# First transfers issued from two queues, three small ones packed into one, and the exp table loaded first

### What does this kernel compute?

```python
def _weight_quant(w):
    scale = 1.0 / jnp.clip(jnp.mean(jnp.abs(w)), 1e-05, None)
    q = jnp.clip(jnp.round(w * scale), -1.0, 1.0) / scale
    return w + jax.lax.stop_gradient(q - w)
...
    h = _rmsnorm(x, qkv_norm_w, eps)
    qkv = h @ _weight_quant(qkv_w).T
...
    x = x + _L0_attn_a_ref(_layernorm(x, axis=-1), ...)
    x = x + _L0_ffn_ref(_layernorm(x, axis=-1), ...)
    x = x + _L0_attn_b_ref(_layernorm(x, axis=-1), ...)
    x = x + _L0_ffn_ref(_layernorm(x, axis=-1), ...)
```

### What does the change do?

SyncE issued all loads. Now ScalarE issues six of them at the start of its list: the second half of wqkv, x blocks 0 and 1 to 2, and the three fold weights (bdiag, wq, wk). SyncE keeps the rest, and in its list the output projection's weight (wproj) now stands ahead of x blocks 3 to 7. The identity matrix, the small table and the qkv norm row, three transfers of 64, 19.5 and 128 KB, become one of 128 x 423 values with one semaphore; the norm row is no longer spread over the partitions by the transfer, but lies in HBM once for each. The constants and the rest of the rows move to the front of their arrays and are loaded whole. ScalarE loads the exp table ahead of its first activation and no longer between the first and the second. The order of the computing steps on the other engines is as before.

```diff
+F_ID, F_QKVN, F_END = (39, 167, 423)
...
+        first = sb("first", [P, F_END])
+        sm = first[:, 0:S_END]
+        ident = first[:, F_ID:F_ID + P]
+        norm_row = first[:, F_QKVN:F_QKVN + D]
...
         @block.sync
         def _(sp):
-            for k in range(KH):
-                sp.dma_start(wqkv_f[:, k, :], wqkv[:, k, :]).then_inc((ld_wqkv0, ld_wqkv1)[k], 16)
-            sp.dma_start(xs[:, 0, :], x_t[:, 0, :]).then_inc(ld_x0, 16)
-            sp.dma_start(ident, cst[:, C_ID:C_ID + P]).then_inc(ld_id, 16)
-            sp.dma_start(sm[:], small).then_inc(ld_sm, 16)
-            sp.dma_start(rw[:, 0:R_B1], rows[:, 0:R_B1].to_broadcast([P, R_B1])).then_inc(ld_norms, 16)
-            sp.dma_start(c[:, C_DIFF:C_END], cst[:, C_DIFF:C_END]).then_inc(ld_c, 16)
-            sp.dma_start(xs[:, 1:3, :], x_t[:, 1:3, :]).then_inc(ld_x1, 16)
+            sp.dma_start(wqkv_f[:, 0, :], wqkv[:, 0, :]).then_inc(ld_wqkv0, 16)
+            sp.dma_start(first[:], small).then_inc(ld_first, 16)
+            sp.dma_start(c[:], cst).then_inc(ld_c, 16)
+            sp.dma_start(wproj_f[:], wproj).then_inc(ld_wproj, 16)
             sp.dma_start(xs[:, 3:NT, :], x_t[:, 3:NT, :]).then_inc(ld_x, 16)
-            sp.dma_start(wproj_f[:], wproj).then_inc(ld_wproj, 16)
-            for to, w in ((bd, bdiag), (wq_n, wq), (wk_n, wk)):
-                sp.dma_start(to[:], w).then_inc(ld_fold, 16)
             for g in range(GROUPS):
                 sp.dma_start(last_row[g], wlast[:, group(g)].to_broadcast([P, 512])).then_inc(ld_last, 16)
             for k in range(KH):
                 sp.dma_start(we_f[:, k, :], wexp[:, k, :]).then_inc((ld_e0, ld_e1)[k], 16)
-            sp.dma_start(rw[:, R_B1:R_END], rows[:, R_B1:R_END].to_broadcast([P, R_END - R_B1])).then_inc(ld_rows, 16)
+            sp.dma_start(rw[:], rows.to_broadcast([P, R_END])).then_inc(ld_rows, 16)
...
         @block.scalar
         def _(act):
+            act.dma_start(wqkv_f[:, 1, :], wqkv[:, 1, :]).then_inc(ld_wqkv1, 16)
+            act.dma_start(xs[:, 0, :], x_t[:, 0, :]).then_inc(ld_x0, 16)
+            act.dma_start(xs[:, 1:3, :], x_t[:, 1:3, :]).then_inc(ld_x1, 16)
+            for to, w in ((bd, bdiag), (wq_n, wq), (wk_n, wk)):
+                act.dma_start(to[:], w).then_inc(ld_fold, 16)
...
+            exp_table()
             scaled_weights(1)
-            exp_table()
             scaled_weights(2)
```

More of the change, by code:

```diff
@@ L31 @@
 ROUND = 1.5 * 2.0 ** 23
-C_ID, C_DIFF, C_TT, C_CAUSAL, C_BLOCK, C_IOTA, C_EVEN, C_ODD, C_REV, C_VALID, C_SIGN, C_END = (
-    0, 128, 256, 384, 512, 640, 648, 649, 650, 651, 659, 661)
+C_DIFF, C_TT, C_CAUSAL, C_BLOCK, C_IOTA, C_EVEN, C_ODD, C_REV, C_VALID, C_SIGN, C_END = (
+    0, 128, 256, 384, 512, 520, 521, 522, 523, 531, 533)
 S_DECAY, S_HNORM, S_ROUTER, S_S, S_NORM, S_PROJN, S_END = 0, 2, 3, 19, 35, 37, 39
-R_QKVN, R_B1, R_B2, R_OUTB, R_RLAST, R_END = (
-    0, 256, 768, 1280, 1536, 1544)
+F_ID, F_QKVN, F_END = (39, 167, 423)
+R_B1, R_B2, R_OUTB, R_RLAST, R_END = (
+    0, 512, 1024, 1280, 1288)
 W_Q1, W_K1, W_Q2, W_K2, W_V = (D * i for i in range(5))
@@ L69, in build @@
         c = sb("c", [P, C_END])
-        sm = sb("sm", [P, S_END])
+        first = sb("first", [P, F_END])
+        sm = first[:, 0:S_END]
+        ident = first[:, F_ID:F_ID + P]
+        norm_row = first[:, F_QKVN:F_QKVN + D]
         rw = sb("rw", [P, R_END])
@@ L171, in build @@
                     kT[:, n].rearrange("p e k t -> p (e k t)") for n in LAST_ROW_AT]
-        ld_c, ld_sm, ld_rows, ld_x0, ld_x, ld_norms = (
-            sem("ld_c"), sem("ld_sm"), sem("ld_rows"), sem("ld_x0"), sem("ld_x"), sem("ld_norms"))
+        ld_c, ld_first, ld_rows, ld_x0, ld_x = (
+            sem("ld_c"), sem("ld_first"), sem("ld_rows"), sem("ld_x0"), sem("ld_x"))
         ld_wqkv0, ld_wqkv1, ld_wproj, ld_fold, ld_b, ld_e0, ld_e1, ld_last, ld_wout = (
@@ L196, in build @@
         b_xr = sem("b_xr")
-        ld_id = sem("ld_id")
         ld_x1 = sem("ld_x1")
@@ L222, in build @@
             sem("b_inter"), sem("b_sq"), sem("b_red"), sem("b_sum"), sem("b_root"), sem("b_inv"), sem("b_newton"))
-        ident = c[:, C_ID:C_ID + P]
         causal = c[:, C_CAUSAL:C_CAUSAL + P]
@@ L377, in norm_weights @@
             def norm_weights():
-                pool.wait_ge(ld_sm, 16)
+                pool.wait_ge(ld_first, 16)
                 pool.tensor_tensor(norm2[:], sm[:, S_NORM:S_NORM + KH], sm[:, S_PROJN:S_PROJN + KH],
@@ L492, in token_decays @@
                 act.wait_ge(ld_c, 16)
-                act.wait_ge(ld_sm, 16)
+                act.wait_ge(ld_first, 16)
                 act.activation(lam_k[:], sm[:, S_S:S_S + HEADS], ACT.Exp, scale=c[:, C_REV:C_REV + 1])
@@ L879, in turn_h @@
                 if n == 0:
-                    pe.wait_ge(ld_id, 16)
+                    pe.wait_ge(ld_first, 16)
                 since(pe, p_hn, n + 1)
@@ L1484, in centred @@
                 if n == 0:
-                    dve.wait_ge(ld_norms, 16)
+                    dve.wait_ge(ld_first, 16)
                 since(dve, p_mv, n + 1)
@@ L1488, in centred @@
                 dve.scalar_tensor_tensor(out=hn[:, n % 2], in0=xs[:, n, :], scalar=mv_a[:, n, 0:1],
-                                         in1=rw[:, R_QKVN:R_QKVN + D], op0=ALU.subtract, op1=ALU.mult).then_inc(p_hn, 1)
+                                         in1=norm_row, op0=ALU.subtract, op1=ALU.mult).then_inc(p_hn, 1)
             def lo_h(n):
@@ L2162, in constants @@
     a = np.zeros((P, C_END), np.float32)
-    a[:, C_ID:C_ID + P] = p == t
     a[:, C_CAUSAL:C_CAUSAL + P] = p <= t
@@ L2181 @@
     A, B, F = "L0_attn_a_", "L0_attn_b_", "L0_ffn_"
-    small = np.zeros((P, S_END), np.float32)
+    small = np.zeros((P, F_END), np.float32)
+    small[:, F_ID:F_ID + P] = np.arange(P)[:, None] == np.arange(P)[None, :]
+    small[:, F_QKVN:F_QKVN + D] = a[A + "qkv_norm_w"]
     small[:, S_DECAY:S_DECAY + KH] = np.repeat(a[A + "s"], DH).reshape(KH, P).T
@@ L2190 @@
     rows = np.concatenate([
-        a[A + "qkv_norm_w"],
         np.tile(a[B + "fq1_b"], HEADS), np.tile(a[B + "fk1_b"], HEADS),
```

### What did one profiled run look like?

The page is one execution under the profiler, slowest core; times in us unless marked ns, Lnnn a source line. Parts: engine busy times, 40 slices in busy tenths (PEclk is TensorE's granted clock), DMA queues, the critical chain, the costliest instruction groups (busy, mean ns, idle before and its releaser), DMA issues.

```text
span 179.7 us, 4327 instructions; the slowest of 8 cores (176.8 to 179.7 us)
## 1 busy us (share of the span) xinstructions
PE 170.3 (95%) x1540; PEld 149.2 (83%) x1540; DVE 143.4 (80%) x413; ACT 86.7 (48%) x216; POOL 62.3 (35%) x95
## 2 busy tenths in 40 slices
PE   7998996799899999999999999999999999999994
PEld 7997994598788988988989888889898877897784
DVE  0788976978999898999898989897876986835472
ACT  2298799636756355565153244233442525232240
POOL 5003459939882323340161246143321331101000
PEclk9999999659999999999999999999999999999999
DMA  5899996000000000000000000000000000000000
GB/s 173 162 300 305 297 329 208 10 0 4 0 5 0 0 2 4 0 0 4 4 2 2 4 0 0 4 0 0 5 0 0 0 0 4 0 4 2 0 0 29
DMA packets 4116, 8.36 MB, mean 47 GB/s; under 512 B 512, under 2 KB 1920, under 8 KB 3840
## 3 DMA queue, kind: packets, MB, share of 16 engines
q1 hardware_dynamic: 4096, 8.10, 15.2%
HBM read 7.96 MB, written 0.13 MB: 45 GB/s over the span
## 4 chain that ended last, share of the span: by engine, by line
PE 76%; DMA 5%; DVE 4%; SPq 4%; ACT 4%; issue 4%; POOL 1%; DVEq 0%; POOLq 0%; ACTq 0%
PE EX L1091 26%; PE KB L1160 7%; DMA wk_n<-in_wk 5%; PE EX L937 4%; PE TT L1137 3%; PE TT L957 3%; PE GB L1213 3%; PE TT L1013 3%; PE GB L898 2%; PE S L853 2%; PE TT L946 2%; SPq L278 2%; PE TT L981 2%; PE TT L1029 1%; PE TT L1102 1%
## 5 line engine op out<-in xcount | busy, mean ns | idle before, releaser
L1654 DVE SCALAR_TENSOR_TENSOR wout_f<-hb,gates,wout_f 128x256 f32<-128x256 f32 x56 | 28.0, 501 | 2.7 <-issue 0.3
L610 ACT ACTIVATE hb<-EX 128x512 f32<-128x512 f32 x35 | 20.4, 594 | 17.9 <-PE EX L1091 17.0
L1091 PE MATMUL EX<-we_hi,x_hi 128*128 128x512 f32 x68 | 22.2, 408 | 0.0
L1091 PE MATMUL EX<-we_lo,x_hi 128*128 128x512 f32 x68 | 21.4, 395 | 0.0
L1091 PE MATMUL EX<-we_hi,x_lo 128*128 128x512 f32 x68 | 21.3, 395 | 0.0
L1091 PEld LDWEIGHTS EX<-we_hi,x_lo 128*128 128x128 f32 x68 | 12.8, 188 | 3.1
L1091 PEld LDWEIGHTS EX<-we_lo,x_hi 128*128 128x128 f32 x68 | 12.8, 188 | 3.0
L341 POOL TENSOR_TENSOR rs_f<-mv_f,mhalf 128x1 f32<-128x1 f32 x9 | 5.0, 551 | 23.9 <-DVE mv_f L1565 23.9
L1091 PEld LDWEIGHTS EX<-we_hi,x_hi 128*128 128x128 f32 x68 | 11.2, 189 | 1.1
L337 POOL TENSOR_TENSOR r2m<-u,mhalf 128x1 f32<-128x1 f32 x8 | 5.6, 703 | 18.5 <-DVE u L1518 18.5
L840 PE MATMUL S<-ones 128*128 128x128 f32 x72 | 11.0, 320 | 1.0 <-POOL mhalf L294 1.0
(11 more groups left out here) (316 smaller groups left out, 491.5 us busy)
## 6 DMA issues: line engine op xcount, KB each, us to landing
we_f<-in_wexp SPq DMA_DIRECT2D x2, 1024.0 KB, 13.2
wqkv_f<-in_wqkv SPq DMA_DIRECT2D x2, 384.0 KB, 3.7
rw<-in_rows SPq DMA_DIRECT2D x1, 644.0 KB, 16.3
xs<-in_x SPq DMA_DIRECT2D x1, 640.0 KB, 9.7
sbd<-in_wlast SPq DMA_DIRECT2D x2, 256.0 KB, 7.1
kT<-in_wlast SPq DMA_DIRECT2D x2, 256.0 KB, 8.7
c<-in_cst SPq DMA_DIRECT2D x1, 266.5 KB, 6.6
xs<-in_x SPq DMA_DIRECT2D x1, 256.0 KB, 7.2
```

Of the source, the lines that this page charges most:

```text
L610: act.activation(hb[:, g, :], EX[:, g % 2, :], ACT.Gelu_apprx_tanh).then_inc(f_gelu, 1)
L1091: last = pe.matmul(EX[:, g % 2, :], h[:, P * k:P * k + P], w[:, k, group(g)], start=(k == 0 and i == 0), stop=(k == KH - 1 and i == 2))
L1654: dve.scalar_tensor_tensor(out=acc[:, e % 2, :], in0=h, scalar=gates[:, e:e + 1], in1=acc[:, (e + 1) % 2, :], op0=ALU.mult, op1=ALU.add).t ...
```

### How long did it take before?

| what | value |
|---|---|
| median of 3 runs | 181.91 us (180.8 to 182.25) |
| the profiled execution's own time | 181.53 us |
| its span (slowest core, number 3) | 179.7 us (the cores: 176.8 to 179.7) |
| TensorE busy | 170.3 us, 95% of the span |
| VectorE busy | 143.4 us, 80% |
| ScalarE busy | 86.7 us, 48% |
| read from HBM | 7.96 MB |
| the share of all 16 DMA engines' time in the main queue | 15.2% |

### What was expected?

The change acts only on the first 20 us, where the chain of waits runs through the transfer of wk; behind them TensorE is nine tenths busy. -0.7 - 0.3 - 0.1 + 0.5 = -0.6 us gives 181.3 us, range 179.6 to 183.3.

### Did it help?

New time over old: 1.034, so slower.

| | before | after |
|---|---|---|
| time, median | 181.36 us (179.59 to 182.25, 4 runs) | 187.16 us (186.96 to 187.89, 4 runs) |
| profiled execution | 181.53 us | 187.08 us |
| spans of the eight cores | 176.8 to 179.7 us | 181.1 to 185.3 us |
| TensorE busy in the slowest core | 170.3 us | 171.7 us |

The change makes the kernel slower: the ratio after to before is 1.034, with a 95% interval of 1.0251 to 1.0429. In the two profiled executions no core after the change is as fast as the slowest of before.

The account below looks back on a forecast made before the run.

Parts of the forecast that it names:

- the wait for x: VectorE's 0.94 us wait for x blocks 3 to 7 shrinks as three small transfers become one: 0.3 us gained.
- the strongest way to the other side: Sharing with fold weights brings x blocks 3 to 7 about 3 us later, 1 us hidden in the fold's wait: 183.9 us.
- The late start: Both wqkv halves land together near 4.8 us, both reductions follow: 0.3 to 0.7 us later, counted as 0.5 us lost.
- The gain from wk: wk, sixth on ScalarE's queue, lands before 17.6 us; TensorE's 0.80 us idle before the first fold goes: about 0.7 us gained.
- The exp table: Its 1.28 us load leaves the gap between two scalings on ScalarE; VectorE had no idle there: 0.1 us gained at most.

### Why was the prediction wrong?

The prediction was 181.3 us, 0.6 us below the 181.91 us then known of the kernel before, with a range of 179.6 to 183.3 us and a time within 1% of before as the likeliest (0.6; slower by over 1% had 0.18). Measured were 187.16 us against 181.36 us, a ratio of 1.034 (1.0251 to 1.0429).

**The main cause: three fold weights of 256 KB each, moved from behind x to a second queue, take near half of the DMA engines' time away from the loads that are needed first.** From 9 to 15 us SyncE's and ScalarE's queues of one core had 48.5 and 47.2% of that time (38 to 48% for ScalarE's over the eight cores), and SyncE's queue moved 0.80 MB, against 1.50 MB with the folds put back and 1.84 MB before. In the mean of the cores x blocks 3 to 7 landed at 18.5 instead of 13.8 us. VectorE waited 2.8 to 5.0 us for them instead of at most 0.9 us, and the absolute sums of wproj, which stand behind their statistics in VectorE's list, started at 19.16 instead of 14.89 us. With the three transfers alone put back behind x the sums started at 16.56 us and the kernel took 182.54 us, 1.0111 of the 180.64 us that the kernel before took beside it.

**How the loss is made up.** With a full clock a core ended 162.2 to 162.7 us behind the start of those sums, before and after the change, so the 4.3 us by which they came late are 4.3 of the 5.7 us by which the mean span of the cores grew (177.7 to 183.4 us). 2.6 us of them went with the folds put back, another 1.0 us with all loads on SyncE (the split of the first loads, and wproj ahead of x), and 0.7 us stayed with the packing and the early table load. The 1.4 us that are left fall on the six cores whose clock fell; the other two have nothing left over.

**The step that failed: the wait for x was counted as a gain of 0.3 us.** The prediction saw that 768 KB of fold weights would share the engines with x, set against it that three small transfers become one, and let the second win. The bytes say otherwise. By the diff, 2270 KB stood up to and with x blocks 3 to 7 in the one queue; after it, 1758 KB in SyncE's and 1536 KB beside them in ScalarE's, 3294 KB. That is 1024 KB more (the folds, and wproj, which VectorE needs next in any case), and at the some 300 GB/s of the page before, an estimate of 3.5 us. The packing could not pay for it: its one transfer has the 211.5 KB of the three. With all loads on SyncE, packing and table load kept, x landed at 14.7 us, 0.9 us later than before and not sooner, and the kernel took 181.75 us, 1.0065 of the 180.64 us beside it. The same mechanism stood in the prediction as the strongest way to the other side, with x 3 us later and 183.9 us. There the mechanism was right and its size too small: x landed 4.7 us later, and the clock was missing.

**The clock had no term at all.** After the change TensorE idles 2.1 to 4.3 us while VectorE waits for x. On six of the eight cores its granted clock then fell to half, 1.2 of 2.4 GHz, between 17 and 29 us. The time is that of the slowest core, so one such core is enough. The two cores without a fall took 181.1 and 181.3 us, some 3.9 us above the undisturbed ones of before; the slowest took 185.3 us against 179.7. With 10 products of ones put in the gap, the clock stayed full there on every core, and the kernel took 185.91 us although x was as late; the mean span of the cores fell from 183.4 to 181.5 us. The kernel before was not free of this either: its slowest core had a fall between 32 and 41 us.

**The late start was seen and mis-sized.** Two halves of wqkv on two queues land together, and the two reductions of 0.95 us follow one another instead of hiding behind the second landing. 0.5 us was counted; the scaling of the weights starts 0.88 us later in the mean (8.38 to 9.26 us). It is 8.17 us with one queue and 9.08 us with only the folds put back, so it is the split of the first loads that costs it. After the change it is mostly hidden, because VectorE then waits for x anyway.

**The gain from wk did not come.** wk was to land before 17.6 us; in the slowest core it was issued at 4.39 us and landed 13.6 us later, at 18.0 us, against 18.36 us in the slowest core before. The wait for it was gone, but the fold started at 23.35 and not 18.41 us, because the projection ahead of it in TensorE's list hangs on x. A transfer that ends the chain by 0.8 us hides the next one, which was only that much behind. And the 0.7 us were read from one core: of the eight cores of before only the slowest waited for wk, and ScalarE for the fold behind it, while the other seven had nothing to gain there.

**The exp table was judged rightly.** It moved out of the gap between the two scalings, and the kernel with the packing and the early table load but one queue gained nothing.

### What carries over to other kernels?

A second issuing queue does not add bandwidth while the DMA engines are busy: it reorders, and what stands in it takes its part of the pace, here 38 to 48% of the engines' time. So before moving a transfer to it, add up for each awaited load the bytes ahead of it in its own queue and the bytes that will run beside it, and put there only what is needed no later. And where a new wait of some microseconds lands on TensorE, price a fall of its clock on the slowest core too, here 2.8 us behind a wait of 4.3 us. And look up in all cores the wait that a forecast rests on: here it stood in one of eight.

### What did the runs show of the hardware that was not expected?

Two queues with work shared the engines' time from nearly equally (48.5 to 47.2%) to 61 to 38%, by the core. Issuing the second queue's large transfers 3 to 5 us later did not speed the first queue: the rate over 6 us was 220 instead of 267 GB/s in one core. And with one queue, busy all the time, the three small transfers in one and the exp table early, that core moved 236 GB/s from 9 to 15 us and the kernel before 307; why is open. A product of ones of 128 x 128 in f32 is two passes in the trace and takes 0.23 us (24 in 5.52 us), nearly twice what was counted for the fill. And the length of TensorE's idle time alone does not tell whether its clock falls: after the change cores 4 and 7 kept the full clock through waits of 2.4 and 3.0 us, and core 1 fell to half after 2.1 us.
